# A graph-network kernel on one core: the first propagation step takes its crossing rows before its short last block, and landed scatter groups are counted two groups behind

### What is the reference?

```python
def _spmm(edge_index, edge_vals, h, n_nodes):
    row, col = edge_index[0], edge_index[1]
    msgs = edge_vals[:, None] * h[col]
    return segment_sum(msgs, row, num_segments=n_nodes)

def body(_, h):
    return 0.9 * _spmm(edge_index, edge_vals, h, N_NODES) + 0.1 * x
h = fori_loop(0, 10, body, x)          # here x is the first layer's output

x = _layernorm(x + attention(x, src, dst, ...))
x = _layernorm(x + h)                  # the layer that the change touches
x = _layernorm(x + gat(x, ...))
x = _layernorm(x + tensor_product(x, ...))
```

### What was edited?

In the first step the short last block is no longer loaded when its groups have landed but after the crossing rows, and its matmuls come after the folds and the matmuls of the crossing rows instead of before them. The evacuations of the seven PSUM chunks move from between the fold additions to behind the last one, each released by a matmul of the short block. GpSimd waits for the short block's load before it writes the mended rows back. SyncE reloads the kept blocks without waiting for the step's matmuls. Group g of the scatters now waits until group g - 2 has landed, and counts it, instead of group g - 4; this holds for all 104 groups.

```diff
+LAG = 2
+
+def land(pool, c, g):
+    pool.wait_ge(c.scattered[g % RING], (g // RING + 1) * (G * 16))
+    pool.sem_inc(c.landed, 1)
+
 def scatter_half(pool, d, c, g, half):
     b = g % RING
-    if half == 0:
-        if g >= RING:
-            pool.wait_ge(c.scattered[b], g // RING * (G * 16))
-            pool.sem_inc(c.landed, 1)
+    if half == 0 and g >= LAG:
+        land(pool, c, g - LAG)
...
-            for k in range(TN):
+            for k in range(TAIL):
                 sp.wait_ge(c.landed, sp.value_load(c.need[0:1, k:k + 1], min_val=1, max_val=NG))
                 if k < KEEP:
                     load_kept(k)
                 elif k < TAIL:
                     load_ring(0, k)
-                else:
-                    load_tail()
             sp.wait_ge(c.landed, NG)
             sp.wait_ge(used[0], turns + 1)
             sp.dma_start(extra, d.A[NC * NC:TRASH].rearrange("(p r) -> p r", p=NG)).then_inc(extra_in, 16)
+            load_tail()
             sp.wait_ge(x_stored, 16)
             sp.wait_ge(scattered, 32)
-            sp.wait_ge(block_done, len(chunks))
             for k in range(KEEP):
                 load_kept(k)
+            sp.wait_ge(block_done, len(chunks))
             load_tail()
...
-            for g in range(NG - RING, NG):
-                pool.wait_ge(c.scattered[g % RING], (g // RING + 1) * (G * 16))
-                pool.sem_inc(c.landed, 1)
+            for g in range(NG - LAG, NG):
+                land(pool, c, g)
...
+            pool.wait_ge(tail_in, 48)
             pool.wait_ge(added, len(pieces))
...
-            tail_block(0)
+            pe.wait_ge(h_ready, len(quads))
             pe.wait_ge(extra_in, 16)
             pe.wait_ge(h_crossed, 16)
             for n, ((a, z), (b, e)) in enumerate(zip(chunks, pieces)):
                 if n:
                     pe.wait_ge(added, n)
                 nc.tensor.matmul(p_fold[0:NG, 0:e - b], c.same_row[:], extra[:, b:e], start=True,
                                  stop=True).then_inc(folded, 1)
-                nc.tensor.matmul(p_chunk[n], h_cross[:], extra[:, a:z], start=False, stop=True).then_inc(block_done, 1)
+                nc.tensor.matmul(p_chunk[n], h_cross[:], extra[:, a:z], start=False, stop=False)
+            tail_block(0)          # its matmuls now end each chunk and count block_done
...
             for n, (a, z) in enumerate(pieces):
                 dve.wait_ge(folded, n + 1)
                 nc.vector.tensor_tensor(whole[:, a:z], whole[:, a:z], p_fold[0:NG, 0:z - a], ALU.add).then_inc(added, 1)
+            for n in range(len(chunks)):
                 evacuate(0, n)
```

More of the change, by code:

```diff
@@ L1443, in tail_block @@
             def tail_block(i):
-                pe.wait_ge(tail_in, 48 if isinstance(i, int) else 96)
+                first = isinstance(i, int)
+                pe.wait_ge(tail_in, 48 if first else 96)
                 pe.wait_ge(h_ready, i * len(quads) + len(quads))
@@ L1448, in tail_block @@
                     at = n // 2 * CH
-                    nc.tensor.matmul(p_chunk[n], h[own, TAIL, :], tail[own, at:at + z - a], start=False, stop=False)
+                    last = nc.tensor.matmul(p_chunk[n], h[own, TAIL, :], tail[own, at:at + z - a], start=False, stop=first)
+                    if first:
+                        last.then_inc(block_done, 1)
             def row_block(i, k, ends):
```

### What did one profiled run look like?

The page is one execution under the profiler, slowest core; times in us unless marked ns, Lnnn a source line. Parts: engine busy times, 40 slices in busy tenths (PEclk is TensorE's granted clock), DMA queues, the critical chain, the costliest instruction groups (busy, mean ns, idle before and its releaser), DMA issues. The chain is left out here.

```text
span 3818.5 us, 65105 instructions
## 1 busy us (share of the span) xinstructions
PE 3145.0 (82%) x17339; PEld 2183.0 (57%) x17339; DVE 1988.1 (52%) x6084; ACT 1129.8 (30%) x3628; POOL 1716.9 (45%) x1715
## 2 busy tenths in 40 slices
PE   5677777777669699999999999966777765989897
PEld 3566666666554355555555555535555553888887
DVE  5789999999820000000000000027999975777776
ACT  2333333333210000000000000037888854333333
POOL 4457777777577000000000000026777762777774
PEclk8666666666679799999999999977778876999999
DMA  9964444444247675576557556624333312445553
GB/s 303 357 200 116 120 114 118 117 115 119 58 172 242 225 279 190 194 271 220 192 206 286 185 199 257 229 73 99 75 77 76 77 46 87 133 135 138 138 138 102
DMA packets 279319, 618.44 MB, mean 162 GB/s; under 512 B 111517, under 2 KB 196307, under 8 KB 250880
## 3 DMA queue, kind: packets, MB, share of 16 engines
q1 hardware_dynamic: 195920, 448.75, 34.1%
q0 software_dynamic: 80480, 166.61, 16.4%
q10 hardware_dynamic: 2848, 2.29, 0.2%
HBM read 557.59 MB, written 59.88 MB: 162 GB/s over the span
## 5 line engine op out<-in xcount | busy, mean ns | idle before, releaser
L1464 PE MATMUL prop_p_h<-prop_ring,all_acc 128*128 128x448 f32 (+1 forms) x2520 | 954.5, 539 | 9.8 <-DMA prop_ring<-scratch_A 9.8
L1464 PEld LDWEIGHTS prop_p_h<-prop_ring,all_acc 128*128 128x128 f32 x2520 | 476.7, 190 | 468.7 <-issue 458.2
L1513 DVE SCALAR_TENSOR_TENSOR all_acc<-prop_p_h,all_acc 128x448 f32<-128x448 f32 (+1 forms) x70 | 43.5, 622 | 1168.2 <-PE prop_p_h L1464 1163.4
L1677 PE MATMUL tp_p_sum<-tp_pick,tp_msg 128*128 128x128 f32 x4160 | 491.1, 278 | 71.8 <-DVE tp_msg L1632 71.8
L378 POOL COPY fin_w_row<-all_ident 128x128 f32<-128x128 f32 x1 | 0.3, 287 | 1213.3 <-POOLq L66 1213.3
L922 POOL DMA_INDIRECT attn_gat<-scratch_kv_rows,all_index x416 | 412.9, 992 | 252.1 <-issue 167.4
L1677 PEld LDWEIGHTS tp_p_sum<-tp_pick,tp_msg 128*128 128x128 f32 x4160 | 473.3, 192 | 90.0 <-issue 77.9
L1581 POOL DMA_INDIRECT tp_gat<-scratch_tp_rows,all_index x416 | 421.9, 1014 | 142.5 <-issue 105.4
L782 POOL DMA_INDIRECT scratch_A<-matrix_add,matrix_to x416 | 407.6, 980 | 155.5 <-issue 117.6
L922 POOL DMA_INDIRECT gat_gat<-scratch_xw_rows,all_index x416 | 406.4, 977 | 151.6 <-issue 127.3
L1543 ACT COPY all_acc<-prop_p_t 128x512 f32<-128x512 f32 (+1 forms) x70 | 37.8, 540 | 1359.8 <-PE prop_p_t L1440 1359.8
(11 more groups left out here) (251 smaller groups left out, 4955.1 us busy)
## 6 DMA issues: line engine op xcount, KB each, us to landing
prop_ring<-scratch_A SPq DMA_DIRECT2D x180, 1600.0 KB, 8.1
scratch_A<-fill_zeros SPq DMA_DIRECT2D x25, 1600.0 KB
attn_win<-scratch_q_rows SPq DMA_DIRECT2D x416, 64.0 KB
attn_key_row<-scratch_key SPq DMA_DIRECT2D x104, 256.0 KB
prop_kept<-scratch_A SPq DMA_DIRECT2D x8, 1600.0 KB, 17.1
attn_gat<-scratch_kv_rows,all_index POOLq DMA_INDIRECT x416
scratch_A<-matrix_add,matrix_to POOLq DMA_INDIRECT x416
gat_gat<-scratch_xw_rows,all_index POOLq DMA_INDIRECT x416
```

What stands on the lines that cost most here:

```text
L1464: last = nc.tensor.matmul(p_chunk[n], h[:, k, :], rows[:, a:z], start=k == 0, stop=ends)
L1513: nc.vector.scalar_tensor_tensor(ht[:, a:z], p_chunk[n], 1.0 - ALPHA, x01[:, a:z], ALU.mult, ALU.add).then_inc(evacuated, 1)
L1677: last = nc.tensor.matmul(p_sum[b % 2][:, t, :], msg[b % 2][:, t, k, :], pick[b][:, t, :], start=k == 0, stop=k == 4)
```

### How long did it take before?

| | before |
|---|---|
| time, median of 3 (lowest to highest) | 3817.33 us (3813.01 to 3817.47) |
| the profiled execution's own time | 3820.21 us |
| its span in the profile | 3818.5 us |
| granted TensorE clock, mean | 0.843 |
| busy PE / DVE / ACT / POOL | 3145.0 / 1988.1 / 1129.8 / 1716.9 us |
| propagation stage in the trace | from about 1103 to about 2440 us |
| its first step | from about 1103 to about 1304 us |

### What was predicted before the run?

It took the first step's end to be bound by the path from last scatter through gather, additions and write-back to reload, not TensorE; gains of 1 + 2 = 3 us gave 3814 us, range 3803 to 3836.

### Did it help?

Run time stayed within half a per cent, up by 0.32%.

| | before | after |
|---|---|---|
| time, median (lowest to highest) | 3817.4 us (3813.01 to 3818.68), 8 runs | 3828.8 us (3822.72 to 3837.32), 8 runs |
| ratio after to before | | 1.0032, 95% interval 1.0024 to 1.0041 |
| span of the profiled execution | 3818.5 us | 3827.2 us |
| granted TensorE clock, mean | 0.843 | 0.845 |
| busy PE / DVE / ACT / POOL | 3145.0 / 1988.1 / 1129.8 / 1716.9 us | 3134.5 / 1987.2 / 1129.7 / 1716.7 us |

What follows compares the result with a forecast made beforehand.

Steps and rivals of the forecast that it cites:

- the slower case: Whole kernel: the outcome that the change makes it slower, given chance 0.28 against 0.45 same and 0.27 faster.
- The path is not TensorE's; what is moved lies beside it: End of first propagation step: moved matmuls and evacuations go into the 16.1 us that TensorE waits for the reload.
- The fold chain loses an evacuation between additions, 1 us: End of first step, first addition to write-back: 13.4 us, estimated to shorten by 1 us without evacuations between additions.
- The last ring block is loaded earlier, TensorE's 9.77 us go, and the last scatters land 2 us earlier: Last scatter to gather, 12.1 us: earlier load removes TensorE's off-path 9.77 us wait and saves 1 to 6 us, likeliest 2.
- the likeliest case: End of first step: fold chain 1 us plus earlier scatter landing 2 us, gain 3 us, to 3814 us.
- the strongest way to slower: Scatters: waiting for group g - 2 stalls GpSimd where landing exceeds 5.1 us; 3841 us in all, a good chance.
- 27 us had been worked out with 7 us for every landing: Scatters: at 7 us landing each group takes 6.05 us instead of 5.1, so 28 groups lose 27 us.

### Why was the prediction wrong?

The main cause: with the landed count moved from four groups behind to two, GpSimd waits for its own scatters. In the profiled execution after, its 112 scatters of the propagation stage took 153.1 us instead of 141.4, and everything to the end of the first step hangs on the last of them. With the count alone changed the kernel was slower by 0.21% (0.11 to 0.30%); with the new order alone it was within the noise (1.0004, 0.9994 to 1.0013). Both together measured 3828.8 us against 3817.4, 0.32% slower (0.24 to 0.41%). The forecast was 3814 us, 3 us faster; the range held the time only because its upper end, 3836 us, had been drawn towards the slower case.

The mechanism: a group takes 5.1 us to issue, so a wait for the group two before it is free as long as that group's landing takes less than the issue of the one group in between. Measured with the count one group behind, the gap from a group's last issue to the next scatter was 1.96 us while the DMA engines were idle and 4.5 to 7.3 us while the 1.6 MB blocks of the first step were loaded. With the block loads held back, the count two behind stalled nothing: 141.7 us. The Trainium skill, "DMA: Bandwidth & Descriptors", Anatomy of one DMA, gives about 2.0 us fixed for a DMA issued by GpSimd. On idle engines the trace agrees, with 2.15 us from the start of a group's last issue to its last semaphore increment; beside the loads the same stretch took 4.7 to 7.5 us, so the figure did not hold there. The same page of the Trainium skill, Queues, rings and completion order, says that a DMA engine takes turns between the queues that have work, a packet at a time. The late landings beside the loads would fit that, but no run here varied the packets, so how the loads delay the landings stays open.

Point by point:

- **"The path is not TensorE's; what is moved lies beside it": right.** From last scatter to reload it was 59.5 us before, 59.9 after, and 60.4 with the new order alone. The short block's matmuls and the evacuations did go into the wait for the reload, and nothing came of it because they had not been on the path.
- **"The fold chain loses an evacuation between additions, 1 us": failed.** First addition to write-back took 13.45 us before, 14.72 after, 14.03 with the new order alone and 14.01 with the new count alone. VectorE was not the limit: where the granted clock is at the upper of its two levels, 2.4 GHz (0.99 from 1280 to 1288 us before, 0.96 from 1295 to 1303 us after), additions follow each other every 1.7 us in either order, a fold and the addition that it waits for. Ahead of that the clock stood at 1.2 GHz (0.50) in both. Of the 1.3 us that the chain grew, 0.7 lie in one more addition at the lower level and 0.6 between the last addition's start and the write-back (0.99 us before, 1.55 after). The second part appears in both runs with the new order and in neither with the old one; its reason was not looked for.
- **"The last ring block is loaded earlier, TensorE's 9.77 us go, and the last scatters land 2 us earlier": failed.** That load starts 2.88 us before the last scatter in both traces (1242.05 and 1255.53), TensorE's wait grew to 19.25 us, and from last scatter to gather it took 12.1 us before and 12.3 after. The old count had not been late at this place. Before the change SyncE's wait for this load was ended by the count in the loop behind all scatters (L1415 of the kernel before), at 1242.0 us, while three scatters had still to start:

```profile
SPq L1378 <- POOLq L1415: 13.2, 1, 13.2
```

So GpSimd's queue had run ahead of its scatters and was already counting each group as it landed. With either count and in either order, this load starts 2.2 us after the start of the last scatter of the last group but one. Keeping loads away from the last scatters is worth little, too: with all block loads held back, the last scatter's last semaphore increment came 7.9 us after its start, in one execution, against 8.7 before.

- **The step that decided: choosing the likeliest case.** The wait for the group two behind was named as the strongest way to slower, but it stood at nothing in the sum of the likeliest case, since the rows quoted no landing in the middle of the stage. It measured 11.8 us in the profiled execution, and the 3 us of gains that the sum counted did not come. The trace of before did hold a warning: from 1110 to 1240 us the loads moved 291 GB/s on average while the scatters went out beside them.
- **Its size: 27 us had been worked out with 7 us for every landing.** Eight of the 28 groups stalled, by 0.8 to 1.9 us above the usual gap, 11.8 us in all with a few smaller ones. In the profiled execution with the count alone changed they were 6.0 us. Stalls that differ between executions would fit the wider scatter of the times, 3822.7 to 3837.3 us after against 3813.0 to 3818.7 before; this is not shown.

How much of the 0.32% beyond the 0.21% of the count alone belongs to the new order stays open; the intervals overlap.

### What carries over to other kernels?

A wait for one's own earlier DMA is free only while the DMA lands within the time that the instructions issued in between take; so price it with a landing time taken beside the traffic that will run there, not on idle engines. Before counting an earlier signal as a gain, look for the wait that ends last: here a count taken two groups sooner released nothing that the end of the step waited for. Moving work off a stretch pays only if that work was what the stretch waited for.

### What did the runs show that was not expected?

- The last of the four 128-element scatters of a group, 4 bytes an element, lands 2.15 us after its start on idle DMA engines and up to 7.5 us after it beside block loads.
- The last scatter of all lands late whatever runs beside it. Its last semaphore increment comes 8.7 us after its start before the change and 9.0 after it (8.9 with either half of the change alone), and still 7.9 us after it with every block load held back, where the scatter just ahead of it had landed in 2.15 us. GpSimd's count follows that landing within 0.1 us. The gather of the crossing nodes' features, issued right behind this scatter, lands 0.2 us after it in all five traces; whether that gather is the reason was not tried.
